# Mirrored attention scores by a permutation of 128 in transpose mode instead of a product with a 112-column matrix

## The chip, the cores and the metric

One core of a Trainium2 chip runs the whole program in one launch. The metric is the device time of one execution in microseconds. Engines are named as in the profile: PE multiplies matrices (PEld loads its weights), DVE and ACT work elementwise, POOL is the general-purpose engine, SP issues transfers.

## The reference

The input is 32 samples of 128 tokens with 128 channels, and a condition vector per sample. Cut to what matters:

```python
x = x + attn(cond(x, cond_512))            # modulated linear, relu, decaying scan over tokens, linear
kx = modulated_linear(x, cond_512)          # [32, 128, 128] as 16 heads of 8
scores = einsum('bnhd,bnjd->bnhj', kx, kx) / sqrt(8)   # per token: 16 x 16 heads
out = einsum('bnhj,bnjd->bnhd', softmax(scores), kx)
z = modulated_linear(out, cond_512)
x = x + expert_w * (gelu(z @ w1[e] + b1[e]) @ w2[e] + b2[e])   # e = argmax of softmax(z @ gate_w), 8 experts
```

Queries and keys are the same tensor, so the score of head h with head h+f equals the score of head h+f seen from the other side with offset 16-f.

## The kernel before

The 32 samples are worked in NG = 8 groups of G = 4. A group passes through stages (head, keys, scores, softmax, value sums, output, routing), and each engine's program is written out by hand as a loop over steps s in which stages of up to five groups are interleaved; a round below is one step of that loop. Engines meet only at semaphores, and each works its own list in order.

After the last group's routing come 39 expert tiles of 128 tokens. Tokens are scattered to DRAM by expert (`scatter`), loaded back per tile (`load_z`), transposed, and multiplied by the expert's two weight matrices. Twelve early tiles (EARLY = 12) start once five groups are scattered; the others wait for the full counts.

The scores are the part that the change touches. With tokens on the partitions, POOL multiplies the keys with themselves shifted by f = 1 to 7 heads (`score_products`), ACT squares them for f = 0 (`diagonal`), and POOL forms the products of offset 8 apart (`opposite_products`). PE adds the eight depth products by accumulating transposes (`score_sums`), so that for sample k and offset f and head h the sum stands at partition 16 f + h of `ps_s`, with the tokens in the columns. ACT copies them to `st_sb` (`score_out`, L770).

`score_tokens(g, half)` brings two samples back to tokens on the partitions, in `ps_e[:, k, offset, head]`. For each sample it does a transpose with the identity (`turn`, L526, recorded at the helper's line L453), which fills offsets 0 to 7, and a product with the constant matrix `mirror` at L527, which fills offsets 9 to 15 by picking the score of the other side. Offset 8 is filled by DVE: `opposite_sums` (L982) waits for `s_score_ps`, which the last product of `score_tokens` raises, and sums the products of offset 8 straight into `ps_e`. Then DVE takes the maxima over the 16 slots (`maxima`, L987) and subtracts them (`differences`, L993), ACT takes exponentials (L774, L780, L783), and the weighted values are formed by DVE (`value_products`, L1022, samples 0 to 2) and POOL (`last_value_products`, L407, sample 3). PE sums them over heads (`value_sums`), ACT scales the result (`attS`), and DVE divides by the softmax sum (`divide`, L1014, `attT`).

On DVE a round has, in this order among others: `divide(c)`, then for the next group `opposite_sums(b, 0)`, `maxima(b, 0)`, `differences(b, 0)`, `value_products(b, 0)`, `opposite_sums(b, 1)`, `maxima(b, 1)`; `differences(b, 1)` opens the next step. On PE: the value sums of samples 0, 1, 3, 2, `head_hidden`, `score_sums(b, 0)`, `reciprocals(c)`, `score_tokens(b, 0)`, and in the next step `head_out`, `ranks`, `score_sums(c, 1)`, `out_product`, `score_tokens(c, 1)`. In the step of round 7 DVE computes the early tile table (`early_table`) before `divide`.

PE waits once for the load of `mirror` (`s_mir_ld`, L597) before its first group. SP issues that load third, after the parameters and a group of x.

Of the kernel before, what the change touches and what calls it, by code (L numbers as in the profile page):

```python
# [16 lines left out]
def adaln_attn_ffn(nc, xT, condaff, params, mirror_in, w1, w2, b2, out):  # L17
# [3 lines left out]
    H, D = 16, C // 16  # L21
# [2 lines left out]
    GT = G * L  # L24
    NG = B // G
    HALF = H // 2
    MIR = (HALF - 1) * H
    FK = F // P
    T = B * L
    CAP = T + P  # L30
# [15 lines left out]
    with ExitStack() as ctx:  # L46
        def sb(name, shape, dt=F32):
            return ctx.enter_context(nc.sbuf_tensor(name, shape, dt))
# [5 lines left out]
        ps_e = ctx.enter_context(nc.psum_tensor("ps_e", [P, G, H, H], F32))  # L54
# [22 lines left out]
        ones = sb("ones", [P, P])  # L77
        mirror = sb("mirror", [P, MIR])
        iota_e = sb("iota_e", [P, G, NE])
# [369 lines left out]
        def _(pe):  # L449
            mm = nc.tensor.matmul  # L450

            def turn(dst, src, start=True, stop=True):
                return mm(dst, src, ident, is_transpose=True, start=start, stop=stop)  # L453
# [13 lines left out]
            for j in range(3):  # L467
                last = mm(ps_d[:, j * B:(j + 1) * B], affsT[:, j, :], condT[:, :], start=True, stop=True)
# [4 lines left out]
            for j in range(3):  # L473
                last = mm(ps_zl[:, 512 + j * B:512 + (j + 1) * B], sqT[:, j, :], styles2[:, j, :], start=True, stop=True)
# [42 lines left out]
            def score_tokens(g, half):  # L517
                pe.wait_ge(s_dsum_sb, 2 * g + half + 1)
                if g:
                    pe.wait_ge(s_esum_sb, g)  # L520
                    for k in (2 * half, 2 * half + 1):
                        if k < G - 1:
                            pe.wait_ge(s_av_sb[k], g)
                for k in (2 * half, 2 * half + 1):
                    st = st_sb[:, k * P:(k + 1) * P]
                    turn(ps_e[:, k, 0:HALF, :].rearrange("p o h -> p (o h)"), st)  # L526
                    last = mm(ps_e[:, k, HALF + 1:H, :].rearrange("p o h -> p (o h)"), st, mirror[:, :], start=True, stop=True)  # L527
                last.then_inc(s_score_ps, 1)

            def value_sums(g, k):  # L530
# [68 lines left out]
            for s in range(NG + 5):  # L599
# [18 lines left out]
                if 0 <= c < NG:  # L618
                    score_tokens(c, 1)
# [46 lines left out]
                if 0 <= b < NG:  # L666
                    score_tokens(b, 0)
# [627 lines left out]
```

## Time and profile before

| | us |
|---|---|
| median of three runs | 297.45 (297.03 to 298.78) |
| the profiled execution's own time | 299.51 |
| its span, first to last instruction | 297.8 |
| PE busy | 258.3 (87%) |
| PE weight load busy | 219.7 (74%) |
| DVE busy | 211.3 (71%) |
| ACT busy | 185.2 (62%) |
| POOL busy | 167.1 (56%) |
| mean granted PE clock, as a share of the full one | 0.961 |

Busy shares are averages over the setup (to about 25 us), the eight rounds (to about 180 us) and the expert tiles (to the end). Times of instructions are counted from the start of the span. In brackets a timeline names what ended an engine's idle time before an instruction.

### The profile page before, as it was taken

Reading aid. Unit: us, or ns where it says so; the run is one execution under the profiler, and the core shown is the slowest. Engines: PE = TensorE matmul, PEld = TensorE weight load, DVE = VectorE, ACT = ScalarE, POOL = GpSimd, SP = SyncE. Lnnn points to the kernel's source line nnn. Section 1 sums busy time; section 2 is a strip of 40 time slices with the busy share of each in tenths; the row PEclk is TensorE's granted clock in tenths of the full one; section 3 lists DMA queues with packets and bytes.
Section 4 is the critical chain, followed back from the end, with each engine's and each line's share of the span. In section 5 each row is a group of like instructions: output and inputs, shape, how many; then the busy total and the mean of one; then the engine's idle time right before and its main releaser. Section 6 shows DMA issues by size and latency. Waiting matters only on the chain.

```text
span 297.8 us, 6422 instructions
## 1 busy us (share of the span) xinstructions
PE 258.3 (87%) x1845; PEld 219.7 (74%) x1846; DVE 211.3 (71%) x469; ACT 185.2 (62%) x509; POOL 167.1 (56%) x121
## 2 busy tenths in 40 slices
PE   4988797999999999999999891997679999999950
PEld 4533667778778788788787781987578989999940
DVE  1531299697997997989979999736726667676640
ACT  1648247587686585875855623559536788888820
POOL 4001809539269498598695992746723445445550
PEclk9999799999999999999999997899959999999995
DMA  6941010010100200301002002213454333444300
GB/s 173 414 187 35 0 37 1 3 35 0 37 0 3 106 2 20 106 2 53 21 0 73 1 18 70 69 67 110 161 132 101 99 88 95 104 104 98 84 17 0
DMA packets 17290, 20.32 MB, mean 68 GB/s; under 512 B 2983, under 2 KB 14187, under 8 KB 17009
## 3 DMA queue, kind: packets, MB, share of 16 engines
q1 hardware_dynamic: 14256, 13.31, 16.5%
q0 software_dynamic: 2784, 6.33, 6.0%
q10 hardware_dynamic: 224, 0.37, 0.4%
q8 instruction: 13, 0.21, 0.3%
q14 instruction: 13, 0.10, 0.1%
HBM read 12.48 MB, written 7.97 MB: 69 GB/s over the span
## 4 chain that ended last, share of the span: by engine, by line
POOL 33%; PE 31%; issue 21%; SPq 4%; ACT 3%; DMA 3%; DVE 2%; POOLq 1%; ACTq 1%
POOL qk L390 14%; POOL av L407 10%; PE ps_e L586 7%; PE bank L575 7%; POOL expert_rows L416 6%; PE bank L453 4%; PE bank L462 3%; PE bank L586 3%; PE ps_e L575 3%; DMA zin<-expert_rows 2%; POOL qk L398 2%; SPq L311 1%; PE bank L481 1%; SPq L274 1%; DMA expert_rows<-rows,pos 1%
## 5 line engine op out<-in xcount | busy, mean ns | idle before, releaser
L390 POOL TENSOR_TENSOR qk<-kext 128x1792 f32<-128x1792 f32 x16 | 55.1, 3446 | 24.7 <-ACT kext L756 24.7
L453 PE MATMUL bank<-identg,av 128*128 128x128 f32 x512 | 61.4, 277 | 4.0 <-POOL av L407 4.0
L453 PEld LDWEIGHTS bank<-identg,av 128*128 128x128 f32 x512 | 57.7, 142 | 9.5 <-POOL av L407 5.7
L423 POOL DMA_INDIRECT out_dram<-x2s,oid x39 | 38.4, 983 | 41.6 <-DVE x2s L1162 40.4
L407 POOL TENSOR_TENSOR av<-e,kext 128x2048 f32<-128x2048 f32 x8 | 34.5, 4309 | 43.5 <-ACT e L780 43.5
L1022 DVE TENSOR_TENSOR av<-ps_e,kext 128x2048 f32<-128x2048 f32 x24 | 54.8, 2283 | 0.2 <-ACT ps_e L774 0.2
L416 POOL DMA_INDIRECT expert_rows<-rows,pos x32 | 31.1, 973 | 12.6 <-issue 8.2
L453 PEld LDWEIGHTS bank<-identg,qk 128*128 128x128 f32 x256 | 30.3, 147 | 6.1 <-issue 4.2
L453 PE MATMUL bank<-identg,qk 128*128 128x128 f32 x256 | 32.5, 283 | 0.9 <-POOL qk L390 0.9
L586 PE MATMUL ps_e<-w2s,qk 128*128 x208 | 30.1, 291 | 1.4 <-ACT qk L834 0.8
L575 PE MATMUL bank<-zt,w1t 128*128 128x128 f32 x208 | 28.5, 281 | 1.5 <-ACT zt L824 1.5
L586 PEld LDWEIGHTS ps_e<-w2s,qk 128*128 128x128 f32 x208 | 26.8, 202 | 2.6 <-issue 2.0
L575 PEld LDWEIGHTS bank<-zt,w1t 128*128 128x128 f32 x208 | 26.2, 197 | 1.6 <-ACT zt L824 1.6
L819 ACT ACTIVATE w1t<-w1s 128x512 f32 x39 | 24.2, 620 | 0.2
L834 ACT ACTIVATE qk<-qk 128x512 f32<-128x512 f32 x39 | 24.0, 615 | 0.0
L1151 DVE TENSOR_TENSOR qk<-bank,b1t 128x512 f32<-128x512 f32 x26 | 18.0, 691 | 5.9 <-PE bank L575 5.9
L453 PE MATMUL bank<-identg,zin 128*128 128x128 f32 x39 | 11.3, 290 | 10.1 <-DMA zin<-expert_rows 10.1
L833 ACT ACTIVATE b2t<-b2s 128x128 f32 x39 | 12.1, 310 | 11.7 <-DVE qk L1151 10.9
L824 ACT ACTIVATE zt<-bank 128x128 f32<-128x128 f32 x39 | 10.2, 262 | 13.6 <-PE bank L453 13.5
L966 DVE TENSOR_TENSOR_SCAN stT<-decayt,bank 128x512 f32<-128x512 f32 x8 | 9.8, 1221 | 12.2 <-ACT bank L728 12.2
L1156 DVE TENSOR_TENSOR inp<-ps_e,b2t 128x128 f32<-128x128 f32 x26 | 7.6, 291 | 14.7 <-PE ps_e L586 14.7
L774 ACT ACTIVATE ps_e<-ps_e 128x512 f32<-128x512 f32 x8 | 4.7, 582 | 20.0 <-DVE ps_e L993 20.0
(165 smaller groups left out, 514.3 us busy)
## 6 DMA issues: line engine op xcount, KB each, us to landing
rest<-expert_rows SPq DMA_DIRECT2D x39, 65.0 KB, 1.9
zin<-expert_rows SPq DMA_DIRECT2D x39, 64.0 KB
w1s<-in_w_dram SPq DMA_DIRECT2D x1, 2048.0 KB, 7.8
w2s<-in_w_dram SPq DMA_DIRECT2D x1, 2048.0 KB, 12.2
x_in<-in_xT_dram SPq DMA_DIRECT2D x7, 256.0 KB, 2.8
expert_rows<-tail SPq DMA_DIRECT2D x9, 129.0 KB, 3.0
out_dram<-x2s,oid POOLq DMA_INDIRECT x39
b2s<-in_b_dram SPq DMA_DIRECT2D x1, 512.0 KB, 13.0
```

Source lines behind the costliest of these rows:

```text
L390: gp.tensor_tensor(dst, q, qo, ALU.mult).then_inc(s_qk_sb, 1)
L407: gp.tensor_tensor(av[k][:, :, :, :], w, vo, ALU.mult).then_inc(s_av_sb[k], 1)
L416: gp.indirect_dma_start(rows_dram[:, :], bass.IndirectOffsetOnAxis(ap=pos[:, i:i + 1], axis=0), rows[:, i, :], None).then_inc(s_scat, 16)
L423: gp.indirect_dma_start(out_rows, bass.IndirectOffsetOnAxis(ap=oid[u][:, 0:1], axis=0), orow[u], None, bounds_check=T - 1, oob_is_err=Fals ...
L453: return mm(dst, src, ident, is_transpose=True, start=start, stop=stop)
L575: last = mm(ps_h[u][:, k * P:(k + 1) * P], w1t[u][:, k * P:(k + 1) * P], zt[u][:, :], start=True, stop=True)
L586: last = mm(ps_y[u], hg[u][:, k * P:(k + 1) * P], w2s[:, bass.ds(r, 1), k, :].rearrange("p a c -> p (a c)"), start=k == 0, stop=k == FK - 1)
L819: a_(w1t[u][:, :], w1s[:, bass.ds(r, 1), :].rearrange("p a f -> p (a f)"), ACT.Copy)
L833: a_(b2t[u][:, :], b2s[:, bass.ds(r, 1), :].rearrange("p a f -> p (a f)"), ACT.Copy)
L834: a_(hg[u], hb[u], ACT.Gelu).then_inc(s_hg_sb[u], 1)
L1022: tt(av[k][:, :, :, :], w, vo, ALU.mult).then_inc(s_av_sb[k], 1)
L1151: tt(hb[u].rearrange("p (k t) -> p k t", k=FK), ps_h[u].rearrange("p (k t) -> p k t", k=FK), b, ALU.add).then_inc(s_hb_sb, 1)
```

## The change

The matrix gets a column block for offset 8 and is then a full permutation of 128 (the block for offset 8 repeats offset 0's row of scores). The product with it is issued with the transpose flag and writes offsets 8 to 15. DVE's `opposite_sums` overwrites offset 8 as before. Nothing else is changed; the twelve early tiles, the order of work and all waits stay.

```diff
@@ -24,7 +24,7 @@
     HALF = H // 2
-    MIR = (HALF - 1) * H
+    MIR = HALF * H
@@ -524,7 +524,7 @@
                 for k in (2 * half, 2 * half + 1):
                     st = st_sb[:, k * P:(k + 1) * P]
                     turn(ps_e[:, k, 0:HALF, :].rearrange("p o h -> p (o h)"), st)
-                    last = mm(ps_e[:, k, HALF + 1:H, :].rearrange("p o h -> p (o h)"), st, mirror[:, :], start=True, stop=True)
+                    last = mm(ps_e[:, k, HALF:H, :].rearrange("p o h -> p (o h)"), st, mirror[:, :], is_transpose=True, start=True, stop=True)
                 last.then_inc(s_score_ps, 1)
@@ -1270,10 +1270,11 @@
-    mirror = np.zeros((H // 2, H, H // 2 - 1, H), np.float32)
-    for f in range(H // 2 + 1, H):
+    mirror = np.zeros((H // 2, H, H // 2, H), np.float32)
+    for f in range(H // 2, H):
         for h in range(H):
-            mirror[H - f, (h + f) % H, f - H // 2 - 1, h] = 1.0
+            mirror[(H - f) % (H // 2), (h + f) % H if f > H // 2 else h, f - H // 2, h] = 1.0
```

## Rows read from the trace of the kernel before

**Rows 1.** Windows: busy PE, PEld, DVE, ACT, POOL, then PE clock, DMA share, GB/s.

```profile
125.00:145.00 20.00, 19.38 (x145) 16.20 (x144) 18.19 (x33) 14.19 (x39) 15.76 (x9) 1.00 0.08 28
```

**Rows 2.** Timeline of DVE in round 5: start, duration, line, out<-in, idle before.

```profile
135.54 0.69 DVE L1014 TENSOR_TENSOR attT<-attS,ps_zl 128x512 f32<-128x512 f32 x1
136.44 0.62 DVE L982 TENSOR_REDUCE ps_e<-qk 128x32 f32<-128x256 f32 x1 [0.22 <-PE ps_e L527]
...
139.44 2.28 DVE L1022 TENSOR_TENSOR av<-ps_e,kext 128x2048 f32<-128x2048 f32 x1
141.64 0.62 DVE L982 TENSOR_REDUCE ps_e<-qk 128x32 f32<-128x256 f32 x1
```

**Rows 3.** Timeline of DVE in rounds 0, 1 and 7.

```profile
37.05 0.62 DVE L982 TENSOR_REDUCE ps_e<-qk 128x32 f32<-128x256 f32 x1 [3.69 <-PE ps_e L527]
...
56.81 0.62 DVE L982 TENSOR_REDUCE ps_e<-qk 128x32 f32<-128x256 f32 x1 [0.20 <-PE ps_e L527]
...
176.33 0.69 DVE L1014 TENSOR_TENSOR attT<-attS,ps_zl 128x512 f32<-128x512 f32 x1
176.93 0.62 DVE L982 TENSOR_REDUCE ps_e<-qk 128x32 f32<-128x256 f32 x1
```

**Rows 4.** Timeline of POOL, the value product of sample 3.

```profile
144.28 4.31 POOL L407 TENSOR_TENSOR av<-e,kext 128x2048 f32<-128x2048 f32 x1 [3.17 <-ACT e L780]
```

**Rows 5.** Timeline of PE in round 5.

```profile
128.69 3.71 PE L453 MATMUL bank<-identg,av 128*128 128x128 f32 x32 [0.58 <-POOL av L407]
...
135.64 0.37 PE L527 MATMUL ps_e<-mirror,st_sb 128*128 128x112 f32 x2
135.85 0.27 PE L453 MATMUL ps_e<-identg,st_sb 128*128 128x128 f32 x1
135.96 0.37 PE L527 MATMUL ps_e<-mirror,st_sb 128*128 128x112 f32 x2
136.17 1.04 PE L492 MATMUL bank<-stT,pars 128*128 128x512 f32 x2
...
140.48 0.37 PE L527 MATMUL ps_e<-mirror,st_sb 128*128 128x112 f32 x2
```

**Rows 6.** All uses of tile mirror: durations in ns, first and last start, who waited.

```profile
L527 PE MATMUL ps_e<-mirror,st_sb x64: 262/268/275, 36.2 to 180.6; 128*128 128x112 f32 x64
L283 SPq DMA_DIRECT2D mirror<-in_mirror_dram x1: 424/424/424, 1.7 to 1.7; - x1
...
  DVE ps_e L982: 5.0, 7
...
DMA to landing us min/median/max: 4.5/4.5/4.5
```

**Rows 7.** The chain that ended last: PE's first product, PE's restart.

```profile
9.96 1.87 PE bank L481 x2
...
186.07 3.47 PE bank L453 x17
```

**Rows 8.** Windows around changes of the granted clock, columns as in the first group.

```profile
32.00:32.50 0.50, 0.49 (x3) 0.49 (x4) 0.36 (x1) 0.10 (x1) 0.50 (x1) 0.50 0.00 0
35.50:36.00 0.50, 0.11 (x1) 0.00 (x0) 0.00 (x0) 0.35 (x2) 0.50 (x1) 1.00 0.00 0
186.07:189.00 2.93, 2.93 (x14) 2.93 (x15) 2.05 (x4) 0.83 (x3) 1.82 (x1) 0.50 0.54 118
189.00:190.00 1.00, 1.00 (x11) 1.00 (x10) 1.00 (x1) 0.00 (x0) 1.00 (x1) 1.00 0.03 6
191.30:197.00 5.70, 5.70 (x55) 5.70 (x54) 2.22 (x11) 3.36 (x9) 4.07 (x5) 1.00 0.24 81
217.50:222.90 5.40, 5.28 (x24) 4.99 (x25) 1.76 (x7) 2.29 (x8) 0.98 (x1) 0.50 0.46 137
```

**Rows 9.** Timeline of PE, first score sums of round 0, last value sums.

```profile
32.01 3.60 PE L453 MATMUL bank<-identg,qk 128*128 128x128 f32 x16 [0.61 <-POOL qk L390]
...
191.30 5.40 PE L453 MATMUL bank<-identg,av 128*128 128x128 f32 x48
```

## Prediction

> **What bounds the kernel now.** I read the busy shares by stretch first, because the share over the whole span mixes three stages. In the rounds of eight token groups PE is busy 19.38 of 20 us and DVE 18.19, at full clock [rows 1]. That alone would make PE the bound and every removed PE microsecond a gain. The timeline of DVE corrects this. One group's `opposite_sums` for half 0 stands at 56.81 in round 1 and at 136.44 in round 5, so a round takes (136.44 - 56.81) / 4 = 19.91 us [rows 2, 3], and the instructions that end each other's waits close a loop through four engines:
>
> - DVE sums and maxima of half 0 at 136.44, the value product of slot k=0 at 139.44, the same sums for half 1 at 141.64, then the differences [rows 2];
> - ACT's exponentials for k=3, which release POOL's value product, from 144.28 for 4.31 us [rows 4];
> - PE's value sums for k=3 and k=2, which waited 0.58 us for that POOL product one round before (128.69, 3.71 us), then the score sums, then the two transposes and two mirror products of `score_tokens(b, 0)` up to 135.96 + 0.37 = 136.33 [rows 5];
> - and DVE again, which stood idle 0.22 us until the mirror product at L527 was there [rows 2].
>
> PE has slack in this loop (the 0.58), POOL too (3.17 us before its product [rows 4]). So what counts is the time of the loop, and the mirror products are on it once per round, not twice. The reader should see in the half-1 rows why: that mirror pair ends at 140.48 + 0.37 = 140.85 [rows 5], and DVE asks for it only at 141.64, straight after its own product of 139.44, which takes 2.28 us [rows 2]. Over the whole trace DVE waited 7 times for L527, 5.0 us in all [rows 6]: 3.69 us in round 0 and 0.20 to 0.22 in rounds 1 to 6 [rows 2, 3]. In round 7 it did not wait: the early tile table of DVE runs there first, and the sums follow the division at 176.33 directly, at 176.93 [rows 3].
>
> **The change, part by part.** *The instruction pair becomes one.* An fp32 mirror product is two PE instructions; 64 stand for 32 products [rows 6]. From start to start the pair takes 136.17 - 135.96 = 0.21 us, a transpose of the same 128x128 source 135.96 - 135.85 = 0.11 [rows 5]. With the transpose flag on, one product should cost what the transpose beside it costs, though it now writes 128 columns instead of 112. That is 0.10 us each, 0.20 per `score_tokens`, 32 x 0.10 = 3.2 us of PE time in the run. The latency at the end stays: 0.26 to 0.27 us for either (a pair of 0.37 begins its second half 0.10 later).
>
> What lies on the path: only half 0, and only where DVE waits for it, rounds 0 to 6. Half 1 is worth nothing, because DVE's value product covers it by 141.64 - 140.85 = 0.79 us; if that cover were gone it would be worth another 0.20 per round. Round 7 is worth nothing either, because the division there ends later than the mirror products.
>
> What is late next: when the mirror product comes 0.20 us earlier, DVE is held by its own division `attT`. The earliest start that DVE showed after a division is 176.93 - 176.33 = 0.60 after its start; at 135.54 + 0.60 = 136.14 against 136.44 there is room for 0.30, by the row's own idle time for 0.22 [rows 2, 3]. Both are at least 0.20, so I take the whole 0.20 and not more. The sum is 7 x 0.20 = 1.4 us.
>
> From the Trainium skill, TensorE: Matmul & The Clock Gate, Terms: its glossary says that the transpose mode is four times faster for fp32. By that the product would fall from 0.21 to 0.05 us, 0.32 per pair, and the room of 0.30 would cap the gain at 7 x 0.30 = 2.1 us (295.35 us); the transposes of this trace take 0.11, half and not a quarter, so their row decides.
>
> *The slot of offset 8.* The product now also writes slot HALF of `ps_e`. DVE's `opposite_sums` writes that slot afterwards and already waits for the same semaphore, so no new wait appears and nobody reads the value between. I cost it at nothing: the 16 columns are in the 0.11 of a 128-column transpose. *The matrix load* grows from 112 to 128 columns, 56 to 64 KB. Its load landed 4.5 us after issue at 1.7 [rows 6], and PE's first product behind that semaphore ran at 9.96 [rows 7]: more than 3 us of cover. One seventh more on 4.5 us is 0.6 us if all of it scaled, still covered; without cover it would cost that 0.6.
>
> *What stands behind the rounds* moves as a block. POOL's chain after its last product of round 6 (two products, four scatters, their landing, SP's loads) releases PE at 186.07 [rows 7], and no mirror product comes after 180.6 [rows 6]. The early expert tiles and the late table keep their order and only start 1.4 us sooner.
>
> *The clock after PE's long wait* is the one unknown that is not rigid. PE restarted at 186.07 at a granted 0.50, the lower of its two levels (1.2 GHz), and was at 1.00 (2.4 GHz) by 189 [rows 7, 8], 2.9 us. After its other long wait it worked from 217.5 to about 222.9 at 0.50, 5.4 us [rows 8]. A restart that comes 1.4 us earlier may meet either. Work at half clock loses half its time: if the 2.9 became 5.4 the loss is 1.25 us, and if it vanished the gain is 1.45. I take no change, since the wait before the restart stays as long as it was, and keep both ends.
>
> **The sum.** The profiled span is 297.8 us and that execution's own time 299.51, that is 1.7 outside the span and 2.06 above the median of 297.45 of the runs shown. The change gives a span of 296.4 and an own time of 298.1; taken off the median, 297.45 - 1.4 = 296.05 us.
>
> **The rivals.**
>
> 1. *A new wait takes the place of the old one.* If the division's end, and not the mirror product, sets DVE's start (the 0.22 idle being only how a queued instruction looks), nothing is gained in rounds 1 to 6 and 0.2 in round 0: 297.25 us. For it: the division ends just 0.2 before. Against it: in round 7, where the mirror products were long done, DVE started 0.30 sooner after the division [rows 3].
>
> 2. *Both halves count.* If half 1 also holds DVE, the gain is 0.40 per round, 2.8 us: 294.65. Against it are the 0.79 us of cover.
>
> 3. *The change does not do what it says.* No row shows a transpose with another matrix than the identity. If the permutation still runs as two passes, now of 128 columns, a product takes 0.21 x 128/112 = 0.24, and each pair adds 0.06 to the loop: 7 x 0.06 = 0.4, 297.85 us, slower than before but not measurably.
>
> 4. *The clock falls in the rounds* (slower). The mirror products are some of the few PE instructions in a round that are not transposes. If transposes do not hold the clock, taking these away could let it fall to 0.50 in the stretch from the value sums to the scores. Its price: 16 transposes took 3.60 us at 0.50 [rows 8, 9] and 32 took 3.71 at 1.00 [rows 5], so a path of 48 transposes costs some 3 x (3.60 - 1.86) = 5.2 us more per round, 36 in seven rounds: some 333 us. It decides as soon as the rounds show a granted clock below 1.00. Against it: in the stretch from 32.01 PE ran 16 transposes and nothing else, and over them the clock went from 0.50 to 1.00 [rows 8, 9]; in 191.3 to 197, where 48 of 55 instructions are transposes of the value sums with no mirror product near, it stayed at 1.00 [rows 8, 9]. The page TensorE: Matmul & The Clock Gate of the Trainium skill, Part 4, states that the full clock does not engage for the transpose mode; this trace contradicts it by these rows, so the rival keeps a small chance.
>
> 5. *The cold stretch differs*: 294.6 or 297.3, as worked out above.
>
> **How the numbers follow.** The forecast 296.05 gets 0.62; rival 1 0.12, rival 2 0.05, rival 3 0.07, rival 4 0.04, rival 5 0.10, half each way. The range goes from 294.6 (the cold stretch gone, both halves) to 297.9 (two passes still) and leaves out rival 4 and the scatter of medians. About 1% is what a measurement here can tell from no change: the three runs of before alone lie 1.75 us apart. Faster than 294.5 needs rival 2 or the lucky half of rival 5 plus some scatter: 0.07. Slower than 300.4 is rival 4 and a little: 0.05. The rest, 0.88, is within 1%: faster by half a per cent.
>
> **What would show it.** Right: 32 instead of 64 instructions on the mirror line, 0.11 us after one another; DVE's idle before `opposite_sums` of half 0 near 0.02 in rounds 1 to 6; a round of 19.7 instead of 19.9; PE's restart near 184.7; PE's wait before the value sums of k=3 still near 0.6, since its loop partners moved along. Wrong: a round that stays at 19.9 (rival 1), a half-1 wait (rival 2), two instructions per product (rival 3), a granted clock below 1.00 between 40 and 178 us (rival 4), or a restart whose cold stretch is not near 2.9 us (rival 5).

## The result, and the profile after

The changed kernel takes 296.09 us (median of 19 runs, 294.97 to 298.09) against 298.38 us for the kernel before, run beside it (median of 19, 296.39 to 299.95). The ratio is 0.995, 95% interval 0.9931 to 0.9969: 1.5 us less, between 0.9 and 2.1. The forecast was 1.4 us less. The two medians lie 2.29 apart, more than that, because the times come in two bunches: the 19 of before at 296.39 to 297.45 (nine) and 298.38 to 299.95 (ten), so that their median is the lowest of the upper bunch, while that of the changed kernel falls in its lower one. The means, 297.96 and 296.37, lie 1.59 apart. The profiled execution has a span of 293.4 us, 4.4 below that of before, three times the gain. So the spans must not be subtracted as they are; the first work is to find which part of the 4.4 belongs to the change.

From the page of the profile: the span with its instructions, and the busy time of each engine.

```profile
span 293.4 us, 6358 instructions
PE 253.8 (86%) x1813; PEld 214.0 (73%) x1814; DVE 211.4 (72%) x469; ACT 185.4 (63%) x509; POOL 167.1 (57%) x121
```

The uses of the tile `mirror`. They answer to [rows 6]: 32 instructions instead of 64, and DVE waits for them once instead of seven times.

```profile
L527 PE MATMUL ps_e<-mirror,st_sb x32: 272/273/273, 34.3 to 177.1; 128*128 128x128 f32 x32
...
  DVE ps_e L982: 1.9, 1
...
DMA to landing us min/median/max: 5.0/5.0/5.0
```

The timeline of DVE: `opposite_sums` of half 0 in rounds 0, 1, 5 and 7, with the division ahead of it in the last two. They answer to [rows 2, 3].

```profile
34.90 0.63 DVE L982 TENSOR_REDUCE ps_e<-qk 128x32 f32<-128x256 f32 x1 [1.86 <-PE ps_e L527]
...
54.46 0.62 DVE L982 TENSOR_REDUCE ps_e<-qk 128x32 f32<-128x256 f32 x1
...
131.37 1.22 DVE L966 TENSOR_TENSOR_SCAN stT<-decayt,bank 128x512 f32<-128x512 f32 x1 [1.11 <-ACT bank L728]
132.61 0.69 DVE L1014 TENSOR_TENSOR attT<-attS,ps_zl 128x512 f32<-128x512 f32 x1
133.32 0.63 DVE L982 TENSOR_REDUCE ps_e<-qk 128x32 f32<-128x256 f32 x1
...
138.52 0.62 DVE L982 TENSOR_REDUCE ps_e<-qk 128x32 f32<-128x256 f32 x1
...
173.01 0.69 DVE L1014 TENSOR_TENSOR attT<-attS,ps_zl 128x512 f32<-128x512 f32 x1
173.61 0.63 DVE L982 TENSOR_REDUCE ps_e<-qk 128x32 f32<-128x256 f32 x1
```

The timeline of PE: the first score sums, and round 5, which answers to [rows 5].

```profile
31.70 1.97 PE L453 MATMUL bank<-identg,qk 128*128 128x128 f32 x16 [0.61 <-POOL qk L390]
...
125.76 3.71 PE L453 MATMUL bank<-identg,av 128*128 128x128 f32 x32 [0.59 <-POOL av L407]
...
132.72 0.27 PE L527 MATMUL ps_e<-mirror,st_sb 128*128 128x128 f32 x1
132.83 0.27 PE L453 MATMUL ps_e<-identg,st_sb 128*128 128x128 f32 x1
132.94 0.27 PE L527 MATMUL ps_e<-mirror,st_sb 128*128 128x128 f32 x1
133.05 1.02 PE L492 MATMUL bank<-stT,pars 128*128 128x512 f32 x2
```

How these rows are read. The flagged product takes 132.83 - 132.72 = 0.11 us from start to start, as the transpose beside it. From the first mirror product to the instruction behind the block it is now 133.05 - 132.72 = 0.33 us, before 136.17 - 135.64 = 0.53 [rows 5]: 0.20 less. DVE's idle before its sums went from 0.22 to 133.32 - 132.61 - 0.69 = 0.02. A round takes (133.32 - 54.46) / 4 = 19.72 us against 19.91, 0.19 less. From round 0 to round 7 that is 173.61 - 34.90 = 138.71 against 176.93 - 37.05 = 139.88: 1.17 us. With the 0.20 of round 0's own block the change is worth 1.37 us in this pair of traces.

The rest of the 4.4 us is not the change's. The sums of round 0 start 2.15 us sooner: 0.31 because everything up to the first score sums came sooner (31.70 against 32.01), 1.63 because those took 1.97 and not 3.60 us [rows 9], and 0.20 from the block. The first two are not tied to the change: without the flag, in the trace of the wide matrix below, the first score sums also start at 31.69 and take 1.97 us, and with it, in the two last kernels below, they start at 31.90 and take 3.55 and 3.54. From round 7's sums to PE's restart both traces take the same: 182.74 - 173.61 = 9.13 here, 186.07 - 176.93 = 9.14 before. The restart is thus 3.33 us sooner, and the last 1 us or so of the 4.4 lies behind it, where the two kernels issue the same work. Behind the restart PE meets two stretches at a granted clock of 0.50 in either trace: 2.93 and 5.4 us before [rows 8], 4.46 and some 3.3 here (windows below). Counting half of their length as lost, the first costs 0.8 us more here and the second 1.1 less; that explains 0.3 of the 1 us, and the rest stays open.

The chain that ended last, at PE's restart, and windows of the rounds and of the two stretches at half clock behind it (columns as in [rows 1]); they answer to [rows 7, 8].

```profile
182.74 3.86 PE bank L453 x17
```

```profile
20.00:178.00 158.00, 145.56 (x1016) 115.67 (x1014) 134.00 (x235) 103.44 (x276) 109.75 (x51) 1.00 0.09 28
182.74:187.20 4.46, 4.46 (x21) 4.46 (x22) 3.59 (x4) 0.83 (x3) 3.34 (x1) 0.50 0.42 81
214.72:218.00 3.28, 3.19 (x14) 2.90 (x14) 0.54 (x3) 1.72 (x5) 0.20 (x1) 0.50 0.47 141
```

The granted clock is 1.00 (2.4 GHz) over all rounds. After the restart PE worked 4.46 us at 0.50 (1.2 GHz), where before it was 2.93 [rows 8].

### The profile page after: what moved, and what is told of

Same layout as the page of the kernel before. It is cut to its first block, busy times and chain, and to the rows that moved or that the text cites. A ratio compares the mean times of both kernels' runs of the same rounds, so it can differ in the third digit from the quotient of the medians.

```text
span 293.4 us, 6358 instructions
## 1 busy us (share of the span) xinstructions
PE 253.8 (86%) x1813; PEld 214.0 (73%) x1814; DVE 211.4 (72%) x469; ACT 185.4 (63%) x509; POOL 167.1 (57%) x121
## 2 busy tenths in 40 slices
DMA packets 17288, 20.32 MB, mean 69 GB/s; under 512 B 2854, under 2 KB 14186, under 8 KB 17008
## 4 chain that ended last, share of the span: by engine, by line
POOL 33%; PE 29%; issue 20%; ACT 4%; SPq 3%; DVE 3%; DMA 2%; POOLq 1%; ACTq 1%
POOL qk L390 15%; POOL av L407 10%; PE ps_e L586 7%; PE bank L575 7%; POOL expert_rows L416 6%; PE bank L453 5%; PE bank L586 3%; PE ps_e L575 3%; PE bank L462 2%; POOL qk L398 2%; DMA zin<-expert_rows 1%; SPq L311 1%; ACT bank L693 1%; DMA expert_rows<-rows,pos 1%; SPq L274 1%
## 5 line engine op out<-in xcount | busy, mean ns | idle before, releaser
L453 PEld LDWEIGHTS bank<-identg,qk 128*128 128x128 f32 x256 | 28.7, 143 | 6.7 <-issue 3.5
L453 PE MATMUL bank<-identg,qk 128*128 128x128 f32 x256 | 30.9, 274 | 1.3 <-POOL qk L390 1.1
L586 PE MATMUL ps_e<-w2s,qk 128*128 x208 | 29.5, 286 | 0.9 <-ACT qk L834 0.8
L586 PEld LDWEIGHTS ps_e<-w2s,qk 128*128 128x128 f32 x208 | 26.0, 197 | 2.2 <-issue 1.6
```

The lines of the kernel that those rows point to most:

```text
L586: last = mm(ps_y[u], hg[u][:, k * P:(k + 1) * P], w2s[:, bass.ds(r, 1), k, :].rearrange("p a c -> p (a c)"), start=k == 0, stop=k == FK - 1)
```

## The experiments

Two theories stand against each other. Mine: the mirror products matter only in half 0, since they lie on a loop through DVE, ACT, POOL and PE there and are covered in half 1. The rival: PE is the bound, as its busy share suggests, and every removed PE microsecond counts, in either half. A third says that the gain is not in the flag at all. The measure that tells them apart is the round, from DVE's sums of half 0 in round 1 to those of round 5, divided by 4; it repeats far better (19.72 in three of the kernels here, 19.94 in three others) than the whole time, which spreads over some 3 us. Each round stands on one trace. Ratios are to the kernel before, run beside each.

**The flag in one half only.**

```diff
-                    last = mm(..., st, mirror[:, :], is_transpose=True, start=True, stop=True)
+                    if half == 0:     # half == 1 in the second kernel
+                        last = mm(..., st, mirror[:, :], is_transpose=True, start=True, stop=True)
+                    else:
+                        last = mm(..., st, mirror[:, :], start=True, stop=True)
```

> The flag is set for half 0 only; half 1 multiplies by the same 128-column matrix without the flag (two passes). My theory (only half 0 is on the loop): a round of 19.7 us, and the whole gain, 1.4 us below the kernel before. Rival (every removed PE microsecond counts): half the gain, a round of 19.8 us, 0.7 us below the kernel before.

> The flag is set for half 1 only; half 0 multiplies by the 128-column matrix without the flag. My theory: no gain, a round of 19.9 us (or 19.95, since the two products of half 0 have 128 instead of 112 columns, 0.015 us more per instruction), so 0 to 0.4 us above the kernel before. Rival (every removed PE microsecond counts): a round of 19.8 us, 0.7 us below.

With half 0 only: ratio 0.996 (0.9934 to 0.9987), a round of (133.43 - 54.55) / 4 = 19.72 us. With half 1 only: ratio 1.0022 (0.9993 to 1.0051), a round of (136.58 - 56.81) / 4 = 19.94. DVE in rounds 1 and 5, first half 0 only, then half 1 only:

```profile
54.55 0.63 DVE L985 TENSOR_REDUCE ps_e<-qk 128x32 f32<-128x256 f32 x1
...
132.72 0.69 DVE L1017 TENSOR_TENSOR attT<-attS,ps_zl 128x512 f32<-128x512 f32 x1
133.43 0.62 DVE L985 TENSOR_REDUCE ps_e<-qk 128x32 f32<-128x256 f32 x1
```

```profile
56.81 0.62 DVE L985 TENSOR_REDUCE ps_e<-qk 128x32 f32<-128x256 f32 x1 [0.23 <-PE ps_e L530]
...
135.65 0.69 DVE L1017 TENSOR_TENSOR attT<-attS,ps_zl 128x512 f32<-128x512 f32 x1
136.58 0.62 DVE L985 TENSOR_REDUCE ps_e<-qk 128x32 f32<-128x256 f32 x1 [0.25 <-PE ps_e L530]
```

Half 0 alone has the round of the full change, half 1 alone has none of it, and the wait of 0.25 us is back. The rival, 19.8 in both, is out.

**The wide matrix without the flag.**

```diff
-                    last = mm(..., st, mirror[:, :], is_transpose=True, start=True, stop=True)
+                    last = mm(..., st, mirror[:, :], start=True, stop=True)
```

> The matrix of 128 columns, no flag in either half: one part of the change alone. My theory: two instructions per product, 0.24 us from start to start, and a round 0.06 us longer than before, 19.97; 0.4 us above the kernel before. Rival (the gain came from the width of the matrix or its 512-byte rows): 1.4 us below the kernel before.

Ratio 0.9985 (0.9953 to 1.0016), a round of (134.67 - 54.91) / 4 = 19.94. The whole time cannot tell it from before; the round can: it is 0.03 us longer, not 0.2 shorter. PE in round 5, DVE in rounds 1 and 5:

```profile
134.17 0.39 PE L527 MATMUL ps_e<-mirror,st_sb 128*128 128x128 f32 x2
134.40 1.02 PE L492 MATMUL bank<-stT,pars 128*128 128x512 f32 x2
```

```profile
54.91 0.62 DVE L982 TENSOR_REDUCE ps_e<-qk 128x32 f32<-128x256 f32 x1 [0.23 <-PE ps_e L527]
...
134.67 0.62 DVE L982 TENSOR_REDUCE ps_e<-qk 128x32 f32<-128x256 f32 x1 [0.25 <-PE ps_e L527]
```

Still two instructions per product, 0.23 us. The gain is the flag's; the width alone costs a little.

**Half 0 twice.**

```diff
-                    last = mm(..., st, mirror[:, :], is_transpose=True, start=True, stop=True)
+                    for _ in range(2 if half == 0 else 1):
+                        last = mm(..., st, mirror[:, :], is_transpose=True, start=True, stop=True)
```

> The changed kernel, with each flagged product of half 0 issued twice (16 extra instructions in eight rounds, the same values written again). My theory: two extra instructions of 0.11 us on the loop, a round of 19.93 us, and the gain gone: 0 to 0.2 us above the kernel before. Rival (the flagged product is not what sets DVE's start any more): a round stays at 19.72.

Ratio 1.0009 (0.9976 to 1.0042), a round of (134.73 - 54.97) / 4 = 19.94. Two more instructions cost the whole gain. PE in round 5, DVE in rounds 1 and 5:

```profile
133.92 0.38 PE L528 MATMUL ps_e<-mirror,st_sb 128*128 128x128 f32 x2
134.14 0.27 PE L453 MATMUL ps_e<-identg,st_sb 128*128 128x128 f32 x1
134.25 0.38 PE L528 MATMUL ps_e<-mirror,st_sb 128*128 128x128 f32 x2
134.46 1.02 PE L492 MATMUL bank<-stT,pars 128*128 128x512 f32 x2
```

```profile
54.97 0.62 DVE L983 TENSOR_REDUCE ps_e<-qk 128x32 f32<-128x256 f32 x1 [0.22 <-PE ps_e L528]
...
133.81 0.69 DVE L1015 TENSOR_TENSOR attT<-attS,ps_zl 128x512 f32<-128x512 f32 x1
134.73 0.62 DVE L983 TENSOR_REDUCE ps_e<-qk 128x32 f32<-128x256 f32 x1 [0.24 <-PE ps_e L528]
```

**Half 1 three and eight times**: the same edit with `3 if half == 1` and `8 if half == 1`.

> The changed kernel, with each flagged product of half 1 issued three times: 4 extra instructions, 0.44 us of PE time per round, where I say there is cover (in the changed kernel's round at 133 us the last product of half 1 ends at 137.51 and DVE asks at 138.52, 1.0 us later; PE then waits 0.59 us for POOL). My theory: a round stays within 0.05 us of 19.72. Rival (every PE microsecond counts): 20.16 us, 3 us more in all.

> The same with eight issues of each: 14 extra instructions, 1.53 us per round, more than either cover (1.0 us before DVE asks, 0.59 us of PE's wait for POOL). My theory: the cover is eaten and the rest shows, a round longer by 0.5 to 1.0 us, 20.2 to 20.7. Rival (every PE microsecond counts): 21.25 us. Rival (half 1 never matters): 19.72.

Three times: ratio 0.9979 (0.9943 to 1.0016), a round of (133.41 - 54.54) / 4 = 19.72, with 0.44 us more PE work in it. Its whole time cannot be told from that of before (its median, 297.98, even lies above the 297.49 of before beside it), nor from the changed kernel's, since the two intervals overlap; the reading rests on the round, in which these instructions cost nothing. DVE in rounds 1 and 5, and PE's value sums of samples 3 and 2:

```profile
54.54 0.63 DVE L983 TENSOR_REDUCE ps_e<-qk 128x32 f32<-128x256 f32 x1
...
133.41 0.62 DVE L983 TENSOR_REDUCE ps_e<-qk 128x32 f32<-128x256 f32 x1
```

```profile
125.86 3.71 PE L453 MATMUL bank<-identg,av 128*128 128x128 f32 x32 [0.56 <-POOL av L407]
```

In one point this is not as expected: PE's wait for POOL, named as cover, is still 0.56 us where it was 0.59. PE made up the 0.44 us elsewhere, between half 1's block and the value sums of sample 1: this stretch took 143.15 - 137.89 = 5.26 us, in the changed kernel 143.03 - 137.35 = 5.68, with no idle time listed in either.

Eight times: ratio 1.0046 (1.0015 to 1.0078), a round of (136.34 - 55.07) / 4 = 20.32, 0.60 us longer for 1.53 us of work. DVE in rounds 1 and 5, and PE in round 5:

```profile
55.07 0.63 DVE L983 TENSOR_REDUCE ps_e<-qk 128x32 f32<-128x256 f32 x1
...
136.34 0.63 DVE L983 TENSOR_REDUCE ps_e<-qk 128x32 f32<-128x256 f32 x1
...
139.34 2.28 DVE L1023 TENSOR_TENSOR av<-ps_e,kext 128x2048 f32<-128x2048 f32 x1
142.17 0.62 DVE L983 TENSOR_REDUCE ps_e<-qk 128x32 f32<-128x256 f32 x1 [0.55 <-PE ps_e L528]
```

```profile
141.03 1.04 PE L528 MATMUL ps_e<-mirror,st_sb 128*128 128x128 f32 x8
```

The cover of half 1 has an edge: 1.53 us of work against some 1.0 of cover leaves 0.5, and DVE's new wait is 0.55. From the sums of half 0 to those of half 1 DVE takes 142.17 - 136.34 = 5.83 us instead of 138.52 - 133.32 = 5.20 in the changed kernel; this 0.63 accounts for the whole 0.60 by which the round grew.

**What is left on the loop: half 0 without the product.**

```diff
-                    turn(ps_e[:, k, 0:HALF, :].rearrange("p o h -> p (o h)"), st)
+                    last = turn(ps_e[:, k, 0:HALF, :].rearrange("p o h -> p (o h)"), st)
+                    if half == 0 and g:
+                        continue
```

> The changed kernel with the mirror products of half 0 left out after the first group, so that the scores of offsets 9 to 15 of half of the samples are stale: what is left of the mirror product on the loop. Two instructions of 0.11 us go; DVE's start is then held by its division, whose shortest start to start is 0.60 us against 0.71 in the changed kernel. My theory: a round shorter by 0.11 us and not by 0.22, 19.61. Rival (PE alone sets the start): 19.50. Rival (DVE's division already sets it): 19.72.

Ratio 0.9946 (0.9914 to 0.9978), a round of (134.63 - 56.17) / 4 = 19.62: 0.10 less than the changed kernel for 0.22 us of PE work. DVE in rounds 1 and 5:

```profile
56.17 0.62 DVE L984 TENSOR_REDUCE ps_e<-qk 128x32 f32<-128x256 f32 x1
...
134.03 0.69 DVE L1016 TENSOR_TENSOR attT<-attS,ps_zl 128x512 f32<-128x512 f32 x1
134.63 0.62 DVE L984 TENSOR_REDUCE ps_e<-qk 128x32 f32<-128x256 f32 x1
```

The sums start 0.60 us after the division, the shortest distance that the trace of before had shown [rows 3]. So the room was 0.30 us per round, the change took 0.19 of it, and a mirror product that cost nothing at all could have brought 0.10 more.

**The loop elsewhere: the value sums of sample 2 ahead of sample 3.** If the loop is what counts, the 0.59 us that PE waits in it for POOL is worth more than the mirror products.

```diff
-                    value_sums(c, 3)
                     value_sums(c, 2)
+                    value_sums(c, 3)
...
                     value_products(c, 1)
-                    weight_sums(c)
                     value_products(c, 2)
+                    weight_sums(c)
```

> The changed kernel, with the value product of sample 2 moved ahead of the softmax sums on DVE, and its value sums moved ahead of those of sample 3 on PE. In the changed kernel PE waits 0.59 us in each round for POOL's product of sample 3 and then does samples 3 and 2. My theory of the loop: PE does sample 2 in that wait, so the value sums end some 0.5 us sooner and a round takes 19.2 to 19.3 us, 3 us less in seven rounds. Rival (DVE's order costs it back: the sums come later, or the hidden layer's inputs at the clip and the mix set the start): a round of 19.6 to 19.7. Rival (PE's total work is the bound): no change, 19.72.

Median 294.08 us, ratio 0.9857 (0.981 to 0.9904) on six runs: faster than both kernels, since the interval of the changed one was 0.9931 to 0.9969. A round takes (133.40 - 56.02) / 4 = 19.35, 0.37 less than the changed kernel's. PE in round 5, DVE in rounds 1 and 5:

```profile
125.82 3.71 PE L453 MATMUL bank<-identg,av 128*128 128x128 f32 x32 [0.20 <-DVE av L1022]
```

```profile
56.02 0.62 DVE L982 TENSOR_REDUCE ps_e<-qk 128x32 f32<-128x256 f32 x1
...
121.25 4.51 DVE L1022 TENSOR_TENSOR av<-ps_e,kext 128x2048 f32<-128x2048 f32 x2
...
131.45 1.22 DVE L966 TENSOR_TENSOR_SCAN stT<-decayt,bank 128x512 f32<-128x512 f32 x1 [0.72 <-ACT bank L728]
...
133.40 0.63 DVE L982 TENSOR_REDUCE ps_e<-qk 128x32 f32<-128x256 f32 x1
```

It fell 0.05 us short of the expected 19.2 to 19.3, and the rows show a new, shorter wait in the place of the old: DVE's product of sample 2 ends at 121.25 + 4.51 = 125.76, and PE waits 0.20 us for that instead of 0.59 for POOL. The difference is 0.39; DVE's wait ahead of its scan fell by as much, from 1.11 to 0.72, and the round by 0.37.

## Why the prediction was right, point by point

- *The instruction pair becomes one.* 32 instructions, 0.11 us each, 0.20 per pair of samples, the latency unchanged (0.27). Right. The four-times figure of the Trainium skill (TensorE: Matmul & The Clock Gate, Terms) would have given 0.05, as an estimate; the measured 0.11 is half of 0.21.
- *What lies on the path.* Half 0 alone, rounds 0 to 6. Right: the one-half kernels separate the halves, twice the product in half 0 takes the gain back, and 0.44 us more in half 1 costs nothing. The cover of half 1 was real and finite.
- *What is late next.* The division, with room for 0.22 to 0.30 us. Right: DVE's idle fell to 0.02, and without the product the distance closes to 0.60.
- *The sum.* 7 x 0.20 = 1.4 us. Measured: 1.17 over the six rounds from round 0's sums to round 6's, and 0.20 in round 0 itself, 1.37 in the traces; 1.5 (0.9 to 2.1) in the times. That the forecast of 296.05 us stands beside a median of 296.09 is luck: it was taken off 297.45, the median of three runs of before, and 19 runs of before had 298.38. What was right is the difference.
- *The width and the load.* The slot of offset 8 cost nothing; without the flag the wider matrix cost 0.03 us per round, where I had said 0.06 (a pair took 0.23, not 0.24). The load landed 0.5 us later after its issue, under its cover.
- *The clock.* Rival 4 did not happen: 1.00 through all rounds, with fewer instructions in a round that are not transposes. The Trainium skill (TensorE: Matmul & The Clock Gate, Part 4: PE-mode transpose) states that the full clock does not engage for transpose mode. The rows against it are those of before [rows 8, 9], where the clock went from 0.50 to 1.00 over 16 transposes; the rounds, which hold other products too, do not test it as sharply.
- *Wrong in the picture, though not in the sum:* I expected the restart near 184.7 us and a cold stretch near 2.9. They were 182.74 and 4.46. The restart is explained above by the start of that one execution. The cold stretch is the one that the prediction had left open and counted at no change; in this pair of traces it did change, and the second one changed the other way. So the zero for this term is not borne out by the pair; the sum is, by the rounds, which do not contain it.

## What to carry to other kernels

When one engine is busy for 97% of a stage, look for the loop of waits before counting its work: here 0.4 us of PE work per round was removed, half of it was on the loop, and half was worth nothing. An idle time of 0.2 us on another engine, repeated every round, was here a better guide to the gain than the busy share. And price a small change by a repeated interval inside the trace, not by the difference of two spans.

## What the runs showed of the hardware that was not expected

The first score sums are the same 16 transposes after the same PE work in every kernel here, yet took 3.60 us in the trace of before, at a granted clock of 0.50, and 1.97 us in the trace after, at 1.00. Of the ten traces here four show the long form (before, half 1 only, half 0 without the product, sample 2 first: 3.54 to 3.60 us) and six the short one, with and without the flag in both groups. What decides which of the two an execution gets stays open. At 1.63 us this alone is more than the whole gain, and with the cold stretches behind the restart it is the likely, though not shown, cause of the spread of 3 us among runs of one kernel. The times agree with it: in the series of before beside the two half kernels, the 14 runs with a mean granted clock of 0.956 or 0.957 took 298.41 to 299.27 us, and of the 19 with 0.962 to 0.970 all but three took 296.44 to 297.93.
